# Making q and k of the first two groups together, as two halves of each bank, with all engines in a new order

**Trace summary.** The page is one execution under the profiler, slowest core; times in us unless marked ns, Lnnn a source line. Parts: engine busy times, 40 slices in busy tenths (PEclk is TensorE's granted clock), DMA queues, the critical chain, the costliest instruction groups (busy, mean ns, idle before and its releaser), DMA issues.

```text
span 201.2 us, 4078 instructions; the slowest of 8 cores (199.1 to 201.2 us)
## 1 busy us (share of the span) xinstructions
PE 190.0 (94%) x1514; PEld 184.4 (92%) x1514; DVE 149.2 (74%) x320; ACT 108.8 (54%) x319; POOL 75.1 (37%) x84
## 2 busy tenths in 40 slices
PE   7699999899999999999999999999999999999960
PEld 7599999799999999989999989999999999999950
DVE  1283779598997888788897787998777935758274
ACT  3263599565983885562466374655746440773020
POOL 2000002506302556212147542454597052572821
PEclk9999999999999999999999999999999999999998
DMA  5863996997620041000002010300501001004012
GB/s 94 251 204 54 251 311 157 267 298 264 146 81 0 0 75 50 22 5 0 3 2 58 22 42 0 117 3 0 158 3 39 0 3 41 0 0 117 3 39 78
DMA packets 8819, 16.39 MB, mean 81 GB/s; under 512 B 992, under 2 KB 6624, under 8 KB 8800
## 3 DMA queue, kind: packets, MB, share of 16 engines
q1 hardware_dynamic: 8800, 16.13, 28.3%
HBM read 13.77 MB, written 1.57 MB: 76 GB/s over the span
## 4 chain that ended last, share of the span: by engine, by line
PE 83%; DMA 7%; SPq 2%; DVE 2%; issue 2%; ACT 2%; POOL 1%; POOLq 0%; ACTq 0%; DVEq 0%
PE psum L479 67%; PE psum L600 6%; PE psum L586 4%; DMA xT<-xT_in 4%; DMA rows<-rows_in 3%; PE psum L576 3%; PE psum L528 2%; PE psum L624 1%; ACT qkT L696 1%; SPq L416 1%; DVE hT L914 1%; POOL hT_lo L1045 0%; POOLq L131 0%; DVE probs L851 0%; SPq L387 0%
## 5 line engine op out<-in xcount | busy, mean ns | idle before, releaser
L479 PE MATMUL psum<-x1T_hi,w_hi 128*128 128x256 f32 x162 | 46.2, 285 | 0.2 <-DVE v L834 0.2
L479 PE MATMUL psum<-x1T_lo,w_hi 128*128 128x256 f32 x162 | 45.2, 279 | 0.0
L479 PE MATMUL psum<-x1T_hi,w_lo 128*128 128x256 f32 x162 | 45.2, 279 | 0.0
L1045 POOL TENSOR_TENSOR hT_lo<-hT,hT_hi 128x256 fp32r<-128x256 f32 x36 | 28.1, 793 | 35.9 <-DVE hT_hi L922 35.9
L750 ACT ACTIVATE half_z<-psum,cols_scaled 128x256 f32<-128x256 f32 x48 | 22.6, 471 | 30.8 <-PE psum L479 18.9
L914 DVE SCALAR_TENSOR_TENSOR hT<-hT,half_z 128x256 f32<-128x256 f32 x48 | 25.8, 547 | 15.3 <-ACT hT L754 15.0
L479 PE MATMUL psum<-w_hi,hT_hi 128*128 128x384 f32 x96 | 32.9, 342 | 0.3 <-ACT half_z L750 0.3
L479 PE MATMUL psum<-w_hi,hT_lo 128*128 128x384 f32 x96 | 32.3, 336 | 0.0
L479 PE MATMUL psum<-w_lo,hT_hi 128*128 128x384 f32 x96 | 32.2, 336 | 0.0
L479 PEld LDWEIGHTS psum<-x1T_hi,w_hi 128*128 128x128 f32 x162 | 30.4, 188 | 1.1 <-DVE v L834 0.4
L702 ACT ACTIVATE probs<-probs,neg_max 128x128 f32<-128x128 f32 x64 | 24.9, 392 | 11.4 <-DVE neg_max L859 11.3
(11 more groups left out here) (106 smaller groups left out, 406.7 us busy)
## 6 DMA issues: line engine op xcount, KB each, us to landing
stage<-w_in SPq DMA_DIRECT2D x6, 768.0 KB, 8.2
stage<-watt_in SPq DMA_DIRECT2D x8, 192.0 KB, 6.1
x<-x_in SPq DMA_DIRECT2D x4, 384.0 KB, 4.7
x_gamma<-x_in SPq DMA_DIRECT2D x4, 384.0 KB, 3.4
out<-y SPq DMA_DIRECT2D x8, 192.0 KB, 1.9
xT<-xT_in SPq DMA_DIRECT2D x3, 384.0 KB, 5.2
rows<-rows_in SPq DMA_DIRECT2D x1, 960.0 KB, 12.6
stage<-watt_in SPq DMA_DIRECT2D x2, 384.0 KB, 7.1
```

The costliest lines, as they stand in the source:

```text
L479: done = nc.tensor.matmul(out, left[a](step), right[b](step), start=first and n == 0 and m == 0, stop=last and n == len(steps) - 1 and m == 2,
L1045: nc.gpsimd.tensor_tensor(hT_lo[:, f, :], hT[:, f % RING, :], plain(hT_hi[:, f, :]), ALU.subtract).then_inc(hT_lo_by_pool.sem, 1)
```

**Starting point.**

| what | value |
|---|---|
| median of 3 runs | 203.15 us (202.05 to 203.45) |
| the profiled execution: its own time, its span | 203.05 us, 201.2 us |
| spans of the 8 cores | 199.1 to 201.2 us |
| TensorE busy | 190.0 us (94% of the span) |
| VectorE, ScalarE, GpSimd busy | 149.2, 108.8, 75.1 us |
| TensorE busy from 40 to 80, 80 to 120, 120 to 160, 160 to 190 us | 39.54, 39.69, 40.00, 30.00 us |
| TensorE busy from 190 to 201.2 us | 4.45 us |
| share of the last-ending chain | TensorE 83%, transfers 7% |
| bytes moved over the span | 16.39 MB |
| transfers of moved heads (`qkT_last`) | 2.8 us from issue to landing, median |

**Computes.**

```python
def _rmsnorm(x, alpha, gamma):
    x = x * jax.lax.rsqrt(jnp.mean(x * x, axis=-1, keepdims=True) + EPS)
    return alpha * x + gamma
...
q = split_heads(x @ wq + bq)          # 8 heads of 48
k = split_heads(x @ wk + bk)
v = split_heads(x @ wv + bv)
scores = jnp.einsum('bhqd,bhkd->bhqk', q, k) * scaling
scores = scores + attn_bias[:, None, :, :]
attn = jax.nn.softmax(scores, axis=-1)
ctx = jnp.einsum('bhij,bhjd->bhid', attn, v)
ctx = ctx.transpose(0, 2, 1, 3).reshape(b, n, d)
attn_out = ctx @ wo + bo
x = _rmsnorm(x + attn_out, alpha1, gamma1)
ff = jax.nn.silu(x @ w1 + b1) @ w2 + b2     # 384 -> 1536 -> 384
x = _rmsnorm(x + ff, alpha2, gamma2)
...
x = _layernorm(x + layer(x, adj, ...), axis=-1)
```

**Modification.** The first phase now makes q and k of groups 0 and 1. Each of its matmul steps is issued twice with the same weights, once for each group's 256 columns, into the two halves of one bank. The two groups' inputs arrive in chunks, group 1's in the buffer of `x_gamma2`; the real `x_gamma2` is loaded later. The first chunk is worked through in two halves of its weights, all three products for the first half before the second half is needed, and the five `keep_busy` matmuls between the halves are gone. `qk.1` is gone from the TensorE list, and the lists of all five engines are new.

```diff
--- before.py
+++ after.py
 SYNC_ORDER = """
-    ident.0:0 adj.0:0 xT.1:0 heads.0:0-1 xT.2:0 wo.0:0 rows.0:0 w1.0:0 wo.0:2 w1.0:2 heads.1:0-1 wo.0:1 x1.0:0
...
+    wo.0:1 w1.0:2 adj.0:0 xT.2:0 ident.0:0 heads.0:0-1 wo.0:2 x1.0:0 wo.0:0 rows.0:0 heads.1:0-1 xT.3:0 w1.0:0 w2.0:1
+    adj.1:0 x_gamma2.0:0 rows.0:1 w2.0:0 w1.0:1 heads.2:0-1 adj.2:0 w2.0:2 heads.3:0 x1.1:0 adj.3:0 heads.3:1
...
 TENSOR_ORDER = """
-    v.0:0-1@0,1 qk.1:0@2 scores.0:0-1@3,4,5,6 qk.1:1-5@7,2,3,4,0 probsT.0:0@7,2 qk.2:0-3@3,4,0,5 context.0:0@6
-    scores.1:0-1@7,1,2,3 probsT.0:1@4,0 qk.2:4@6 v.1:0@4 context.0:1@7 v.1:1@1 v.2:0@0 probsT.1:0@5,4
...
+    v.0:0-1@6,7 scores.0:0-1@0,1,2,3 v.1:0@4 qk.2:0-2@0,5,1 probsT.0:0@6,0 v.1:1@5 qk.2:3@1 scores.1:0@7,6
+    context.0:0@2 probsT.0:1@3,0 qk.2:4-5@2,0 scores.1:1@1,7 context.0:1@3 attention_out.0:0@2 probsT.1:0@6,0
+    v.2:0-1@4,6 attention_out.0:1@1 context.1:0@7 scores.2:0@3,5 qk.3:0-2@0,2,1 x1T.0:0-1@7,0 attention_out.1:0@2
...
 VECTOR_ORDER = """
-    xT_split.1:0 add_adj.0:0-1 max.0:0-1 xT_split.2:0 v.0:0 norm.0:0-1 add_adj.0:2-3 max.0:2-3 w_hi.0:0 v.0:1
...
+    w_lo.0:5 xT_split.2:0 add_adj.0:0 max.0:0 add_adj.0:1 max.0:1 w_lo.0:2 norm.0:0 v.0:0 norm.0:1 v.0:1 w_hi.0:0
+    add_adj.0:2 max.0:2 add_adj.0:3 max.0:3 probsT.0:0 norm.0:2-3 ctxT_lo.0:0 probsT.0:1 add_adj.1:0-1 max.1:0-1
...
-        xT_hi = sb("xT_hi", [P, KD, NT], F32R)
-        xT_lo = sb("xT_lo", [P, KD, NT], F32R)
+        xs_hi = sb("xs_hi", [P, 2, KD, NT], F32R)
+        xs_lo = sb("xs_lo", [P, 2, KD, NT], F32R)
+        xT_hi, xT_lo, x1T_hi, x1T_lo = xs_hi[:, 0], xs_lo[:, 0], xs_hi[:, 1], xs_lo[:, 1]
...
+        def first_xT(g):
+
+            return (xT[:, :, :], x_gamma2[:, :, :].rearrange("p t n -> p (t n)").rearrange("p (k n) -> p k n", k=KD))[g]
+
+        def qk_product(g, n):
+
+            if g < 2:
+                return first_qk_done.sem, n + 1
+            return qk_done.sem, qk_done.at(g - 2, n + 1)
+
...
-                take(n, "qk", 0, n)
+                take(n, "qk", 1, n)
+                bank_of["qk", 0, n] = n
...
+        def qk_bank(g, n):
+
+            return bank("qk", g, n)[:, NT:] if g == 1 else bank("qk", g, n)[:, 0:NT]
...
             def load_xT(g, _):
 
-                if g == 1:
-                    sp.wait_ge(first_xT_split.sem, KD)
+                if g == 2:
+                    sp.wait_ge(first_xT_split.sem, 2 * KD)
                 else:
-                    sp.wait_ge(xT_split.sem, xT_split.at(g - 2, 1))
+                    sp.wait_ge(xT_split.sem, xT_split.at(g - 3, 1))
                 sp.dma_start(xT[:, :, :], group(xT_d, g, k=KD)).then_inc(xT_in.sem, 16)
 
...
                 if g > 0:
                     sp.wait_ge(z_done.sem, z_done.at(g - 1, TILES))
+                else:
+                    sp.wait_ge(first_xT_split.sem, 2 * KD)
                 sp.dma_start(x_gamma2[:, :, :], group(x_d, g, k=TILES)).then_inc(x_gamma2_in.sem, 16)
...
-            def load_first_xT(k):
-                sp.dma_start(xT[:, k, :], group(xT_d, 0, k=KD)[:, k, :]).then_inc(first_xT_in[k].sem, 16)
+            def load_first_xT(g, k):
+                sp.dma_start(first_xT(g)[:, k, :], group(xT_d, g, k=KD)[:, k, :]).then_inc(first_xT_in[g][k].sem, 16)
 
             sp.dma_start(stage[:, 0, 0:D], watt_d[0:P, 0:D]).then_inc(first_qk_in[0].sem, 16)
-            load_first_xT(0)
+            load_first_xT(0, 0)
+            load_first_xT(1, 0)
             sp.dma_start(stage[:, 0, D : 2 * D], watt_d[0:P, D : 2 * D]).then_inc(first_qk_in[1].sem, 16)
             for k in range(1, KD):
                 sp.dma_start(stage[:, k, 0 : 2 * D], watt_d[k * P : (k + 1) * P, 0 : 2 * D]).then_inc(qk_in[k].sem, 16)
-                load_first_xT(k)
+                load_first_xT(0, k)
+                load_first_xT(1, k)
...
-                for k in range(KD):
-                    for m, (a, b) in enumerate(HI_LO):
+                def products(k, m, blocks):
+                    a, b = HI_LO[m]
+                    for n in blocks:
+                        if k == 0 and m == 0:
+                            free_bank("qk", 1, n)
+                        for g in range(2):
+                            done = nc.tensor.matmul(
+                                qk_bank(g, n), (w_hi, w_lo)[a][:, k, tokens(n)], (xs_hi, xs_lo)[b][:, g, k, :],
+                                start=k == 0 and m == 0 and g == 0, stop=k == KD - 1 and m == 2 and g == 1,
+                            )
+                        if k == KD - 1 and m == 2:
+                            done.then_inc(first_qk_done.sem, 1)
+
+                for half in range(2):
+                    pe.wait_ge(hi_done["qk", 0].sem, half + 1)
+                    for m in range(3):
+                        if half == 0 and m == 0:
+                            pe.wait_ge(first_xT_hi_done.sem, 2)
+                        if half == 0 and m == 1:
+                            pe.wait_ge(first_xT_split.sem, 2)
+                        if m == 2:
+                            pe.wait_ge(lo_done["qk", 0].sem, half + 1)
+                        products(0, m, range(half * QK // 2, (half + 1) * QK // 2))
+                for k in range(1, KD):
+                    for m in range(3):
                         if m == 0:
                             pe.wait_ge(hi_done["qk", k].sem, 1)
-                            pe.wait_ge(first_xT_hi_done.sem, k + 1)
+                            pe.wait_ge(first_xT_hi_done.sem, 2 * k + 2)
                         if m == 1:
-                            pe.wait_ge(first_xT_split.sem, k + 1)
+                            pe.wait_ge(first_xT_split.sem, 2 * k + 2)
                         if m == 2:
                             pe.wait_ge(lo_done["qk", k].sem, 1)
-                        for n in range(QK):
-                            if k == 0 and m == 0 and n == QK // 2:
-                                keep_busy(5)
-                                pe.wait_ge(hi_done["qk", 0].sem, 2)
-                            done = nc.tensor.matmul(
-                                bank("qk", 0, n)[:, 0:NT], (w_hi, w_lo)[a][:, k, tokens(n)], (xT_hi, xT_lo)[b][:, k, :],
-                                start=k == 0 and m == 0, stop=k == KD - 1 and m == 2,
-                            )
-                            if k == KD - 1 and m == 2:
-                                done.then_inc(qk_done.sem, 1)
+                        products(k, m, range(QK))
 
...
         def _(dve):
-            def split_first_xT(k):
-                dve.wait_ge(first_xT_in[k].sem, 16)
-                nc.vector.tensor_copy(xT_hi[:, k, :], xT[:, k, :]).then_inc(first_xT_hi_done.sem, 1)
-                dve.wait_ge(first_xT_hi_done.sem, k + 1)
-                nc.vector.tensor_tensor(xT_lo[:, k, :], xT[:, k, :], plain(xT_hi[:, k, :]), ALU.subtract).then_inc(first_xT_split.sem, 1)
+            def split_first_xT(g, k):
+                nth = 2 * k + g + 1
+                dve.wait_ge(first_xT_in[g][k].sem, 16)
+                nc.vector.tensor_copy(xs_hi[:, g, k, :], first_xT(g)[:, k, :]).then_inc(first_xT_hi_done.sem, 1)
+                dve.wait_ge(first_xT_hi_done.sem, nth)
+                nc.vector.tensor_tensor(
+                    xs_lo[:, g, k, :], first_xT(g)[:, k, :], plain(xs_hi[:, g, k, :]), ALU.subtract
+                ).then_inc(first_xT_split.sem, 1)
+
+            def split_first_lo(half):
+                at = slice(half * D, (half + 1) * D)
+                dve.wait_ge(hi_done["qk", 0].sem, half + 1)
+                nc.vector.tensor_tensor(w_lo[:, 0, at], stage[:, 0, at], plain(w_hi[:, 0, at]), ALU.subtract).then_inc(lo_done["qk", 0].sem, 1)
 
             def split_xT(g, _):
-                dve.wait_ge(xT_in.sem, xT_in.at(g - 1, 16))
-                if g > 1:
-                    held_by = 0 if g == 2 else g - 1
-                    dve.wait_ge(qk_done.sem, qk_done.at(held_by, QK))
-                    dve.wait_ge(v_done.sem, v_done.at(held_by, TILES))
-                hi, lo = xT_parts(g)
-                nc.vector.tensor_copy(hi[:, :, :], xT[:, :, :]).then_inc(xT_hi_done.sem, 1)
-                dve.wait_ge(xT_hi_done.sem, xT_hi_done.at(g - 1, 1))
-                nc.vector.tensor_tensor(lo[:, :, :], xT[:, :, :], plain(hi[:, :, :]), ALU.subtract).then_inc(xT_split.sem, 1)
+                dve.wait_ge(xT_in.sem, xT_in.at(g - 2, 16))
+                held_by = 0 if g == 2 else g - 1
+                dve.wait_ge(*qk_product(held_by, QK - 1))
+                dve.wait_ge(v_done.sem, v_done.at(held_by, TILES))
+                nc.vector.tensor_copy(xT_hi[:, :, :], xT[:, :, :]).then_inc(xT_hi_done.sem, 1)
+                dve.wait_ge(xT_hi_done.sem, xT_hi_done.at(g - 2, 1))
+                nc.vector.tensor_tensor(xT_lo[:, :, :], xT[:, :, :], plain(xT_hi[:, :, :]), ALU.subtract).then_inc(xT_split.sem, 1)
 
...
             nc.vector.memset(probs[:, 0, :], 0.0).then_inc(warm_ready.sem, 1)
-            for k in range(KD):
-                split_first_xT(k)
```

(46 more changed lines are left out.)

69 lines of the change are left out of this document (24 added, 45 removed).

**Estimate beforehand.** TensorE was taken as the limit from 14.8 us on, with gain possible only in the first ten microseconds: 203.15 - 1.0 + 0.4 = 202.55 us, rounded to 202.5 us, between 200.6 and 204.7.

**Outcome.** The edit cost 1.3% of the run time.

The kernel after takes 205.73 us, the median of 6 runs (205.21 to 206.09), beside 203.41 us for the kernel before in the same comparison. The ratio is 1.013, with a 95% interval of 1.0098 to 1.0161: the change makes the kernel slower by 1.3%. The profiled execution took 205.72 us, with a span of 203.5 us on its slowest core and spans of 199.2 to 203.5 us on the eight cores.

A forecast was written before the change was run, and what follows sets the result against it.

The forecast's parts named there:

- the 1.0 us that the first phase was to give: First phase: 2.2 us of products moved ahead of the second chunk, less its 1.2 us later start, leaves 1.0 us gain.
- no products are removed: Whole kernel: the change removes no products, group 1's only move forward, so gain can come only from the first ten microseconds.
- everything behind the first ten microseconds as packed: After the first ten microseconds: TensorE is nearly without a gap up to 190 us, busy 24.71 of 25.20 us from 14.8 us.
- the step that the gain was built on: First phase: 18 more matmuls of 0.12 us each fit before the second chunk, a ceiling of 2.2 us.
- 1.2 us for later transfers: First phase: two more input pieces at about 0.5 us each and a 0.7 us VectorE split delay the second chunk 1.2 us.
- the 11.4 us forecast: First phase: the second chunk was put to start at about 11.4 us, 1.2 us later than before.
- The given-back term: Behind the first phase: group 0's q and k end some 5 us later, so first scores may wait some 0.4 us.
- The rival named in the forecast: Between 20 and 45 us: scores, late row load and group 2's split queue, TensorE stands three more microseconds, 205.6 us; slower: 0.17.

**Why the prediction was wrong.**

The forecast was 202.5 us, with 65% for no change. Measured were 205.7 us, 1.3% slower. The main cause is that products which the change leaves as they are no longer started as close together: the place of one operand costs 0.96 us and the new order of the lists 0.83 us, and the 1.0 us that the first phase was to give shrank to 0.1 us, all in the mean of the eight cores. That no products are removed was seen rightly.

**Behind the first phase: the largest step that failed.** The forecast took everything behind the first ten microseconds as packed and put nothing on it but 0.4 us of waiting. It was packed (24.68 of 25.20 us busy from 14.8 to 40 us, beside 24.71), but not unchanged. The diff also makes the operand of the up products (the first product of the feed-forward part) the second half of a tensor that it shares with the layer's input. With it there, the 432 up products start 0.1197 us apart in place of 0.1175 us. That is 432 x 0.0022 = 0.95 us. Summing the distances between starts by kind, over all eight cores, gives 0.96 us more for these products, out of the 1.50 us by which the last product is later in the mean. One run of 228 products grows from 33.54 to 33.78 us on every core.

With that operand alone put back into its own tensor, the same run took 33.55 us and the kernel 1.0047 times the time before (1.0021 to 1.0073), not 1.013 (1.0098 to 1.0161). The two ratios differ by 0.8%, which is 1.7 us and more than the 1.0 us that the trace shows for this; the intervals allow 1.0 us. With the shared tensors alone put into the kernel before, the run took 33.78 us, and the time of the slowest core rose by 0.15% (-0.21% to +0.52%), which is not told apart from none. The mean span of the eight cores, which one late core rules less, fits the trace both ways. It is 2.0 us above that of the kernel before with the whole change (there beside one execution of the kernel before) and 0.9 us with the operand put back, so about 1.1 us less; and it is 0.8 us above with the shared tensors alone.

The other part is the new order. The transposes of the probabilities take 0.50 us more and the products of the scores 0.33 us more, and both are still there with the operand put back. The traces show where. A block of eight transposes that the new order puts right behind the products of the context takes 1.23 us on every core, beside 0.79 us for most such blocks. One pair of score blocks is taken apart, and two blocks of 16 products take 2 x 1.09 us where one of 32 takes 1.99 us. The first block of scores takes 2.25 us, beside 2.09 us in the mean before.

**In the first phase: the step that the gain was built on.** The forecast counted 0.12 us for each of the 18 products moved ahead of the second chunk, 2.2 us in all, and took off 1.2 us for later transfers. It put nothing on what TensorE does until its first products, which now also need a piece of group 1. On cores 1 and 3 the pace held, and the phase ended at 18.8 and 19.2 us, 1.6 to 2.0 us ahead of the 20.8 us that the kernel before needs for the same products in the mean. That is more than the 1.0 us forecast. There the 1.2 us for transfers was too much: the second chunk started at 10.2 us on core 1 without a wait and at 10.5 us on core 3 with one of 0.3 us, ahead of the 11.4 us forecast. (The terms named for it, two pieces of 0.5 us and a split of 0.7 us, add up to 1.7 us and not to 1.2 us if nothing overlaps.)

On the other six cores TensorE stood for 1.6 to 2.6 us between its unread matmuls (those whose result nobody reads) and its first products, since the piece of group 1 lands at 6.4 us on the slowest core. Their products then ran 0.213 us apart, the rate of 1.2 GHz, until some time between 9.3 and 12.6 us. On the slowest core the first chunk took 6.87 us where core 1 needed 4.39 us, so the slow pace cost it 2.5 us, and its second chunk started at 13.76 us. In the mean over the cores the phase ended at 20.70 us: nearly the whole gain of the pairing was eaten. On the slowest core it ended at 22.40 us, 0.9 us later than on the slowest core before.

That the slow pace hangs on what TensorE does ahead of the products was shown from both sides. With 34 unread matmuls ahead of the first products in place of 14 the pace was 0.12 us on all eight cores, and the phase ended at 20.16 us in the mean. With the unread matmuls between the two halves of the first chunk taken out of the kernel before, products ran at 0.213 us on all eight cores of that kernel. The unread matmuls themselves start at half rate, 0.21 us apart, on every core of both kernels. So on four of the six slow cores the clock had not fallen but not yet risen when the products came, as its first entry of full rate stands at 9.3 to 12.6 us; on two it had risen at 3.9 and 4.4 us and fell at 7.3 and 7.8 us.

**Neither step alone is the whole.** With more unread matmuls the kernel was still 1.0075 times as long as before (1.0038 to 1.0113), partly because TensorE then waited up to 1.7 us for rows that are loaded late. With the new order kept, but group 0 taken first as before, the first phase had no slow stretch and the kernel still took 1.0104 times the time (1.0064 to 1.0145). On its slowest core such a wait of 1.7 us for the late rows was followed by a granted clock of 0.50 from 34.1 to 37.6 us, which cost an estimated 1.7 us more.

**The given-back term held in size but was not the point.** The forecast put 0.4 us on the first scores' waiting. On the slowest core two waits of 0.3 us stood there. Over the eight cores all waits behind the first phase sum to 0.80 us a core, beside 0.86 us in the kernel before, so net nothing was given back in waits.

**The rival named in the forecast came out by its number, not by its way.** It had TensorE standing still 3 us more between 20 and 45 us, for 205.6 us. TensorE was busy 24.47 of those 25 us, beside 24.05 us before. That its number is the measured one is luck: a forecast that looks for the loss in waits alone could not find it.

**What stays open.** Why the place of an operand changes the spacing was not tried further: whether it is the place of the tensor itself or that of what lies behind it. Why transposes right behind the products of the context take longer, and what the kernel would take with the old order kept, no run shows. What more unread matmuls, early rows and the old place would give together was not tried.

**What to carry to other kernels.**

When a forecast rests on "TensorE is packed", compare the start-to-start distance of unchanged products in two traces, not the waits alone: 2 ns on 432 products is a microsecond, and a buffer that was merely put elsewhere can bring it. When a start that is bound by loads gets one more piece to wait for, look at what TensorE does until then: here six of eight cores stood for 1.6 to 2.6 us and then ran products at half rate. Cover the hole with unread matmuls, and then look where the time won is spent next. Where a diff does several things, an edit that undoes a declaration alone can be the most telling run. Where the slowest core of eight changes from run to run, the mean of their spans can show a microsecond that the slowest hides.

**What the runs showed of the hardware.**

- The place of the moving operand in the on-chip memory changed the spacing of 256-column float32 products: 0.1175 us in its own tensor, 0.1197 us as the second half of a shared one, with the same instructions. The Trainium skill ("TensorE: Matmul & The Clock Gate", Part 1, "Wait — 56ns, not 53.3ns?") gives for back-to-back matmuls the columns divided by 2.4 GHz plus 2.5 ns at the upper level, by which 256 columns would be an estimated 109 ns; the measured 118 to 120 ns decide here.
- How long TensorE stood ahead of its products did not alone decide their rate. In the kernel after, cores that stood for 1.27 and 1.38 us kept 0.12 us, and those that stood for 1.61 to 2.59 us had 0.213 us, on core 6 only after eleven products at 0.12 us. With the rows loaded earlier, a core that stood for 1.46 us had the slow pace and one that stood for 2.06 us had not. In the kernel before, 1.60 us behind three products and the unread matmuls left it at 0.12 us.
- A single wait amid packed work was followed by half rate in two traces: behind 1.68 us without work the granted clock was 0.50 from 34.1 to 37.6 us, and behind 2.07 us from 34.3 to 37.7 us.
- At a granted clock of 0.81 a product of 256 columns took 0.133 us, beside 0.12 us at full clock.
